# Batching the statistics of the next tile in the K/V stage of a transformer layer

## The edit

The closure that handled one piece from copy to sum of squares is split. There are now 16 copies, one closure with all 16 sum matmuls, 16 squares, one closure with all 16 matmuls of the squares, and the rows. The first 12 copies are issued inside the normalization loop, one behind each piece from the fifth on; the rest is popped between the projections, 4, 1 and 4 closures behind key heads 1, 2 and 3 and 3 behind each part of V. The last tile has no closures, as before.

```diff
--- before.py
+++ after.py
@@ -329,10 +329,60 @@
                                dc == 0, dc == DC - 1)
                         p1_rows(tinc())
 
+
+                    xn_ = xbuf[(t + 1) % 2]
+                    v_cps = {}
+                    v_sqs = {}
+                    xls_next = []
+
+                    def mk_copy(dc):
+                        def fn():
+                            wait("vector", f"X{dc}", xls_next[dc])
+                            if dc == 0:
+                                gwait("vector", gd.get("xnn_sq"))
+                            v_cps[dc] = vop("tensor_copy",
+                                            xn_[:, dc * 512:(dc + 1) * 512],
+                                            xtt[:, dc * 512:(dc + 1) * 512], inc=True)
+                        return fn
+
+                    def sum_mms():
+                        gwait("tensor", gd.get("bank_l0"))
+                        gwait("tensor", gd.get("bank_l1"))
+                        for dc in range(DC):
+                            wait("tensor", "V", v_cps[dc])
+                            mm(ps[PS_L0][0:1, :], ones1[:, :],
+                               xn_[:, dc * 512:(dc + 1) * 512], dc == 0, dc == DC - 1)
+                        xst["t_sum"] = tinc()
+
+                    def mk_sq(dc):
+                        def fn():
+                            if dc == 0:
+                                wait("vector", "T", xst["t_sum"])
+                            v_sqs[dc] = vop("tensor_tensor",
+                                            xn_[:, dc * 512:(dc + 1) * 512],
+                                            xn_[:, dc * 512:(dc + 1) * 512],
+                                            xn_[:, dc * 512:(dc + 1) * 512],
+                                            ALU.mult, inc=True)
+                        return fn
+
+                    def sq_mms():
+                        for dc in range(DC):
+                            wait("tensor", "V", v_sqs[dc])
+                            mm(ps[PS_L1][0:1, :], ones1[:, :],
+                               xn_[:, dc * 512:(dc + 1) * 512], dc == 0, dc == DC - 1)
+                        xst["t_sumsq"] = tinc()
+                    if t < NT - 1:
+                        pcls = [mk_copy(dc) for dc in range(DC)]
+                        pcls.append(sum_mms)
+                        pcls.extend(mk_sq(dc) for dc in range(DC))
+                        pcls.append(sq_mms)
+                        pcls.append(lambda: p1_rows(xst.pop("t_sumsq")))
+                    else:
+                        pcls = []
+
                     gwait("vector", gd.get("xnn"))
                     vaff = []
                     vsub = []
-                    xls_next = []
                     for dc in range(DC):
                         va = vop("tensor_tensor", xtmp[:, :], xtt[:, dc * 512:(dc + 1) * 512],
                                  invB[:, :], ALU.mult)
@@ -345,38 +395,10 @@
                                 "sync", xtt[:, dc * 512:(dc + 1) * 512],
                                 xT[:, (t + 1) * 512:(t + 2) * 512].rearrange(
                                     "(dc p) t -> p dc t", p=128)[:, dc, :], f"X{dc}"))
+                        if dc >= 4 and pcls:
+                            pcls.pop(0)()
                     v_xn = cnt["V"]
                     gd["invB"] = ("V", v_xn)
-
-                    def mk_pstat(dc, tn):
-                        xn_ = xbuf[tn % 2]
-                        def fn():
-                            wait("vector", f"X{dc}", xls_next[dc])
-                            if dc == 0:
-                                gwait("vector", gd.get("xnn_sq"))
-                            v_cp = vop("tensor_copy", xn_[:, dc * 512:(dc + 1) * 512],
-                                       xtt[:, dc * 512:(dc + 1) * 512], inc=True)
-                            wait("tensor", "V", v_cp)
-                            if dc == 0:
-                                gwait("tensor", gd.get("bank_l0"))
-                                gwait("tensor", gd.get("bank_l1"))
-                            mm(ps[PS_L0][0:1, :], ones1[:, :],
-                               xn_[:, dc * 512:(dc + 1) * 512], dc == 0, dc == DC - 1)
-                            t_s = tinc()
-                            wait("vector", "T", t_s)
-                            v_sq = vop("tensor_tensor", xn_[:, dc * 512:(dc + 1) * 512],
-                                       xn_[:, dc * 512:(dc + 1) * 512],
-                                       xn_[:, dc * 512:(dc + 1) * 512], ALU.mult, inc=True)
-                            wait("tensor", "V", v_sq)
-                            mm(ps[PS_L1][0:1, :], ones1[:, :],
-                               xn_[:, dc * 512:(dc + 1) * 512], dc == 0, dc == DC - 1)
-                            xst["t_sumsq"] = tinc()
-                        return fn
-                    if t < NT - 1:
-                        pcls = [mk_pstat(dc, t + 1) for dc in range(DC)]
-                        pcls.append(lambda: p1_rows(xst.pop("t_sumsq")))
-                    else:
-                        pcls = []
 
                     KB = [PS_S0, PS_S1, PS_G, PS_H]
                     if t == 0:
@@ -392,7 +414,7 @@
                                xb[:, dc * 512:(dc + 1) * 512], dc == 0, dc == DC - 1)
                         t_kp[kvh] = tinc()
                         if kvh >= 1:
-                            for _ in range(2):
+                            for _ in range((4, 1, 4)[kvh - 1]):
                                 if pcls:
                                     pcls.pop(0)()
 
@@ -406,7 +428,7 @@
                                xb[:, dc * 512 + ts_ * 128: dc * 512 + (ts_ + 1) * 128],
                                wv_sb[:, dc * 512:(dc + 1) * 512], dc == 0, dc == DC - 1)
                         t_vp = tinc()
-                        for _ in range(2):
+                        for _ in range(3):
                             if pcls:
                                 pcls.pop(0)()
                         wait("vector", "T", t_vp)
```

## The program it belongs to

```python
# x: (4, 4096, 2048); 16 query heads, 4 key heads, head size 128
x = x + _L0_attn_ref(_layernorm(x, axis=-1), Wq, Wk, Wv, Wo, q_gamma, k_gamma)
x = x + _L0_ffn_ref(_layernorm(x, axis=-1), gate_w, up_w, down_w, ...)
# _L0_attn_ref: q, k, v projections; rmsnorm of q and k; causal softmax;
#               out @ Wo + its (normalized) input
# _layernorm:
m = jnp.mean(x, axis=axis, keepdims=True)
v = jnp.var(x, axis=axis, keepdims=True)
return (x - m) / jnp.sqrt(v + eps)
```

## Where the time went without the edit

| what | value |
|---|---|
| median of 3 runs | 6272.95 us (6272.46 to 6609.84) |
| profiled execution, its own time | 6269.91 us |
| its span, slowest core (all cores) | 6268.1 us (6246.4 to 6268.1) |
| busy share of the span: PE, DVE, ACT | 72%, 29%, 24% |
| granted TensorE clock, all cores | 0.827 to 0.832 |
| 202 to 305 us (one tile): PE busy, DVE busy | 53.5 us, 48.2 us of 103 |

### Its profile

One profiled execution on the slowest core, in us unless ns is written; L12 is line 12 of the kernel. 1 busy time (PEld: TensorE's weight loads), 2 busy tenths in 40 slices (PEclk: granted clock), 3 DMA queues, 4 the chain that ended last, 5 costly groups with the idle time before them and its releaser, 6 DMA issues.

```text
span 6268.1 us, 56928 instructions; the slowest of 8 cores (6246.4 to 6268.1 us)
## 1 busy us (share of the span) xinstructions
PE 4507.8 (72%) x16536; PEld 1586.8 (25%) x16536; DVE 1807.1 (29%) x3415; ACT 1498.1 (24%) x2191; POOL 294.2 (5%) x231
## 2 busy tenths in 40 slices
PE   4455545665676646666656766749999899999998
PEld 1111111111111111111211111224444344444443
DVE  2545433434333343333233333331111211111000
ACT  1101123320444205555035656200110000011000
POOL 0000000000000000000100000000000000000000
PEclk9676756667776868878868878879999999999999
DMA  4101012125110441110711010565655997655696
GB/s 88 54 27 54 27 41 27 21 39 76 21 21 7 56 65 14 14 14 1 111 17 14 7 14 1 61 99 39 41 36 37 114 98 59 41 37 38 48 82 70
DMA packets 670617, 271.19 MB, mean 43 GB/s; under 512 B 541286, under 2 KB 611942, under 8 KB 670318
## 3 DMA queue, kind: packets, MB, share of 16 engines
q0 software_dynamic: 598576, 147.86, 31.3%
q1 hardware_dynamic: 71742, 119.68, 6.7%
HBM read 532.77 MB, written 33.57 MB: 90 GB/s over the span
## 4 chain that ended last, share of the span: by engine, by line
PE 56%; DVE 16%; ACT 14%; issue 7%; DMA 5%; DVEq 1%; ACTq 1%; SPq 0%; POOLq 0%
PE ps L112 42%; PE lacc L112 13%; ACT pbt L124 9%; DVE xnn L132 4%; ACT rowb L124 3%; DVE pbt L132 2%; DVE rowb L132 2%; DMA dbuf<-dw 2%; DVE xtmp L132 1%; ACT rlrow L124 1%; DMA wofc<-wo 1%; DVE rlB L132 1%; DVE qsq L132 1%; DVE qraw L132 1%; DVEq L129 1%
## 5 line engine op out<-in xcount | busy, mean ns | idle before, releaser
L124 ACT ACTIVATE pbt<-ps,biasB,rall 128x512 bf16<-128x512 f32 x1280 | 995.5, 778 | 786.2 <-PE ps L112 404.4
L112 PE MATMUL ps<-pbt,vtok 128*128 128x512 bf16 x1280 | 593.3, 463 | 491.2 <-DVE pbt L132 246.2
L112 PE MATMUL ps<-xn,gbuf 128*128 128x512 bf16 x3072 | 698.5, 381 | 72.6 <-DVE xn L132 72.6
L112 PE MATMUL lacc<-fuse,dbuf 128*128 128x512 bf16 x3072 | 694.3, 389 | 72.5 <-DVE outt L132 54.0
L112 PE MATMUL ps<-xn,ubuf 128*128 128x512 bf16 x3072 | 694.4, 379 | 0.0
L112 PE MATMUL ps<-qhat,khat 128*128 128x512 bf16 x1280 | 604.5, 476 | 5.8 <-DVE qhat L132 5.8
L124 ACT ACTIVATE gact<-ps,gs_sb 128x512 bf16<-128x512 f32 x192 | 131.9, 687 | 1595.7 <-PE ps L112 1595.6
L132 DVE SCALAR_TENSOR_TENSOR fuse<-ps,us_sb,gact 128x512 bf16<-128x512 f32 x192 | 144.1, 751 | 1178.3 <-PE ps L112 1178.2
L132 DVE TENSOR_TENSOR pbt<-pbt 128x512 bf16<-128x512 bf16 x640 | 272.0, 425 | 550.3 <-ACT pbt L124 522.0
L112 PEld LDWEIGHTS lacc<-fuse,dbuf 128*128 128x128 fp8e4 x3072 | 304.9, 100 | 461.9 <-issue 122.6
L112 PEld LDWEIGHTS ps<-xn,gbuf 128*128 128x128 fp8e4 x3072 | 301.5, 98 | 438.6 <-issue 79.0
(11 more groups left out here) (99 smaller groups left out, 2753.8 us busy)
## 6 DMA issues: line engine op xcount, KB each, us to landing
xtt<-xT SPq DMA_DIRECT2D x128, 256.0 KB, 2.7
wqhg<-wq POOLq DMA_DIRECT2D x32, 1024.0 KB, 9.3
wofc<-wo POOLq DMA_DIRECT2D x64, 512.0 KB, 8.6
gbuf<-gw POOLq DMA_DIRECT2D x48, 512.0 KB, 9.2
ubuf<-uw POOLq DMA_DIRECT2D x48, 512.0 KB, 13.5
dbuf<-dw POOLq DMA_DIRECT2D x32, 768.0 KB, 20.4
xtt<-xq SPq DMA_DIRECT2D x64, 256.0 KB, 6.9
x1s<-x1t SPq DMA_DIRECT2D x64, 256.0 KB, 5.8
```

What stands on the lines that cost most here:

```text
L112: eng.matmul(o, l, r, start=st, stop=sp))
L124: eng.activation(out=o, in_=i, func=f, **kw).then_inc(sem["S"], 1))
```

## Measured

The kernel after the change takes 6160.96 us (median of 10 executions), against 6279.12 us of 10 before. The TensorE clock granted to the eight cores is what it was (0.826 to 0.831 in the profiled execution, 0.827 to 0.832 before).

What follows compares the result with a forecast made beforehand. The prediction took a chain of handovers between VectorE and TensorE in the first stage, not a busy engine, as the bound; 19 + 3.4 - 5.8 = 16.6 us a tile, 116 in 7 tiles, 110 kept, gave 6163 us, range 6138 to 6195.

Steps and rivals of the forecast that it cites:

- Projections without stops, 19 us a tile less: First stage, last normalized piece to copy of V's last part: 50.6 us would become 31.4 without stops, 19 less a tile.
- The copies in the normalization, 5.8 us a tile more: First-stage normalization: eleven copies before its last subtraction, 0.44 us and about 0.1 of issue each, add some 5.8 us.
- Key statistics, 3.4 us a tile less: First-stage key statistics: two leftover handovers, 4.35 us, become 16 matmuls mostly hidden behind VectorE; about 1 us stays, 3.4 go.
- The sum, 16.6 us a tile in seven tiles, and what follows only moves up: First stage: 19 + 3.4 - 5.8 = 16.6 us saved a tile, 116 us in 7 tiles; everything behind just moves up.
- The step from 116 down to 110: First-stage projections: gain cut from 116 to 110 us, since a group may now and then fall to the lower clock.
- The way to end slower, a copy held up by the reload of its piece: First-stage normalization: copies wait for reloads; if one held every tile, about 21 us each would outweigh the gain, giving 6304 us.

## Review

### Why the prediction was right

The main cause of the 116 us: TensorE's queue no longer holds a matmul that must wait for VectorE directly ahead of projection matmuls that are ready. In the kernel before, behind each group of 16 projection matmuls stood a sum matmul and then at once a matmul that needs the square, which VectorE could begin only after that sum. TensorE stood still for that round trip: in the traced tile no projection matmul of the next group starts in the 3.1 us of such a stop. In that tile TensorE waited 24 times, 16.6 us in all, for copies and squares, 10.8 us of it between the projection groups; after the change it does so not once. A kernel that keeps the pairs of before, makes no copy in the normalization and no batch of 16, but puts the two square-sum matmuls of a pair one projection group later and both copies of a pair ahead of its first square, starts the next group after 0.95 us, ends its first stage 129.3 us earlier than before and took 6145.7 and 6152.3 us. Early copies do not carry that: with the first 12 copies made in the normalization and the rest as before, a stop still lasted 2.77 us and the first stage ended 18 us later. So it is the place in the queue that gains, and the gain needs neither copies in the normalization nor batches.

The terms, for one tile of the first stage (us; every column is a difference of two starts in the chain of waits of one tile, from one normalization to the next):

| kernel | normalization | projections | key statistics | tile |
|---|---|---|---|---|
| before | 25.5 | 50.6 | 26.1 | 102.2 |
| after | 31.4 | 31.1 | 22.9 | 85.3 |
| only the copies early | 31.4 | 46.4 | 26.1 | 103.9 |
| before, square sums one group later | 25.5 | 34.1 | 23.4 | 83.0 |
| after, all copies late | 25.5 | 30.1 | 22.6 | 78.3 |
| after, square sums one by one | 31.3 | 34.3 | 22.1 | 87.8 |

- **Projections without stops, 19 us a tile less: right.** They fell by 19.5 us, from 50.6 to 31.1; the count was 6.42 + 6 x 3.56 + 3.56 us, which adds up to 31.3. The 96 matmuls behind the first group and the 16 sums follow at about 0.22 us each (80 in 17.39 us, 16 sums in 3.54 us). A matmul that stands alone at full clock, as those inside the stops did, takes 0.38 us.
  The Trainium skill, page "TensorE: Matmul & The Clock Gate", sections "Single matmul latency" and "Back-to-back issue gap", has formulas for both, which give 379 ns alone and 216 ns back to back for 512 columns; these rows agree. The second section of the Trainium skill's page calls that gap the one of isolated matmuls and states about 131 ns for a sustained stream of weight loads and matmuls at 512 columns. That does not hold here: 80 of them in 17.39 us are 217 ns each.
- **The copies in the normalization, 5.8 us a tile more: right.** It grew from 25.5 to 31.35 us. With all copies issued behind the normalization the kernel took 0.9739 of before (interval 0.9689 to 0.9789), and its first stage was 45.5 us shorter than with the change, 6.5 us a tile: so this part of the change is a loss. The prediction had priced it. The copies have to run ahead of their sums, but that kernel made them during the projections, where they cost nothing: the projections took 30.1 us there and the normalization 25.5.
- **Key statistics, 3.4 us a tile less: right.** They fell by 3.2 us, from 26.1 to 22.9. The two handovers left over there (4.35 us) became 16 matmuls in 3.56 us that run while VectorE finishes the first head; VectorE then waits for them 0.9 us.
- **The sum, 16.6 us a tile in seven tiles, and what follows only moves up: right.** The tile fell by 16.9 us and the first stage by 118.9 us; the whole kernel by about 116. The step from 116 down to 110, set aside for groups at the lower clock, was not needed: in the profiled tile the 24 us of projections behind the first 7 all ran at a granted clock of 1.00.
- **The way to end slower, a copy held up by the reload of its piece: did not come.** It rested on one landing of 27.6 us, but that was a load of the very first tile, at the start of the kernel. The reloads inside the stage landed in 2.5 to 3.5 us before and in 2.5 to 3.6 us after. In the traced tile the first copy starts 7.3 us after its piece was last read, and from the first normalization to the last no VectorE instruction shows a wait for these loads.
- **Was it the clock?** Hardly. The clock after the normalization is low in both kernels (0.58 before and 0.60 after for the first 6 to 7 us) and 1.00 in most of the rest. One group of 16 in a tile of before ran at 0.69 and took 5.07 us in place of 3.56; that is 1.5 of the 19.5 us, about 10 us in seven tiles. The prediction counted this group at 3.56 us without saying why it should return to full clock; it did, so this part of the 19 us came without a reason given. In the kernel with the square sums one group later the clock gave about 2.4 of the 19.2 us saved in the traced tile: that group, and a first group of 5.48 us in place of 6.42.

### What to carry to other kernels

Where two engines hand work back and forth, look at what stands in the in-order queue of the busier one directly behind the request: put there work that is ready, and the matmul that needs the answer one group later, and have the inputs of the request made before. Here that sufficed: the first stage became 129.3 us shorter without larger batches or earlier copies. The batches with all copies late did best, 164.4 us; which of their differences brings the other 35 us was not taken apart, but 16 square sums that stand among the projections instead of the key statistics cost 18.0 us in the one pair of kernels that differ in this alone. An operation that was moved into another serial stretch cost its full time there (0.53 us a copy, 5.8 us a tile). And price a change by the chain of one tile, term by term: here three differences read from the rows of one tile gave 116 us, and the first stage became 118.9 us shorter.

### What was not expected of the hardware

In every one of the seven tiles of before, on core 7, one projection group behind the first took 4.98 to 5.07 us in place of 3.56 (granted clock 0.69 in the tile where it was read), though the stops ahead of it were 3.1 us like the others, up to the last, of 3.2 to 3.3 us. With only the copies made early most stops lasted 2.77 us, and in all seven tiles of core 7 the six groups behind the first took 3.56 us (one of them 3.61); in the traced tile with the stops gone the same holds (80 matmuls in 17.39 us). What makes the clock fall in the one case and not in the other stays open.
